# A recurrence over image tokens: r spread by VectorE transposes, and half of the columns with block borders 32 steps later

**Trace summary.** One profiled execution on the slowest core, in us unless ns is written; L12 is line 12 of the kernel. 1 busy time (PEld: TensorE's weight loads), 2 busy tenths in 40 slices (PEclk: granted clock), 3 DMA queues, 4 the chain that ended last, 5 costly groups with the idle time before them and its releaser, 6 DMA issues. The chain is left out here.

```text
span 5008.8 us, 147380 instructions
## 1 busy us (share of the span) xinstructions
PE 4815.9 (96%) x38766; PEld 4482.7 (89%) x38766; DVE 3924.7 (78%) x13465; ACT 3895.2 (78%) x10328; POOL 3783.8 (76%) x5133
## 2 busy tenths in 40 slices
PE   7899999999999999999999999999987999999996
PEld 6799999999999999999999999999876999999995
DVE  7899999999999999999999989999864444444442
ACT  5688888888888888888888888888874666666664
POOL 5688888888888888888888878888772667666664
PEclk9999999999999999999999999999998999999998
DMA  2355555555555555555555555555475788988896
GB/s 59 91 151 148 146 149 146 148 146 148 147 148 146 149 146 144 150 144 150 143 151 144 150 143 151 143 151 150 133 196 217 183 244 251 237 227 244 242 252 152
DMA packets 1692439, 821.25 MB, mean 164 GB/s; under 512 B 1095328, under 2 KB 1623584, under 8 KB 1689936
## 3 DMA queue, kind: packets, MB, share of 16 engines
q1 hardware_dynamic: 1690528, 816.80, 58.0%
q10 hardware_dynamic: 1584, 0.79, 0.1%
HBM read 413.17 MB, written 270.01 MB: 136 GB/s over the span
## 5 line engine op out<-in xcount | busy, mean ns | idle before, releaser
L502 POOL TENSOR_TENSOR x_t<-x_t,y 128x512 f32<-128x512 f32 x512 | 770.4, 1528 | 426.3 <-ACT y L436 426.3
L436 ACT ACTIVATE y<-bank,zbias 128x128 f32<-128x128 f32 x2112 | 775.7, 367 | 391.2 <-PE bank L402 258.3
L458 DVE TENSOR_TENSOR th_t<-x_t,bank 128x512 f32<-128x512 f32 x528 | 529.6, 1045 | 646.1 <-PE bank L373 564.6
L402 PE MATMUL bank<-y,VT 128*128 128x128 f32 x4216 | 869.2, 289 | 10.8 <-issue 10.1
L380 PE MATMUL bank<-th_t,WzT 128*128 128x128 f32 x4224 | 807.2, 277 | 12.3 <-DVE th_t L458 12.0
L662 PEld LDWEIGHTS bank<-WqT,xh 128*128 128x128 f32 x4096 | 538.7, 192 | 245.3 <-issue 245.3
L402 PEld LDWEIGHTS bank<-y,VT 128*128 128x128 f32 x4216 | 671.5, 189 | 59.6 <-issue 13.0
L805 ACT ACTIVATE onT<-bank,orstd 128x128 f32<-128x128 f32 x1920 | 547.3, 368 | 139.9 <-POOL orstd L897 139.1
L380 PEld LDWEIGHTS bank<-th_t,WzT 128*128 128x128 f32 x4224 | 636.9, 193 | 20.3 <-DVE th_t L458 20.1
L787 ACT ACTIVATE thT<-bank,srstd 128x128 f32<-128x128 f32 x1920 | 547.3, 368 | 80.9 <-POOL srstd L878 51.4
L919 POOL TENSOR_TENSOR rstd<-veps,minus_half 128x4 f32<-128x4 f32 x512 | 530.8, 1037 | 76.2 <-POOL veps L915 1.2
(11 more groups left out here) (150 smaller groups left out, 11335.3 us busy)
## 6 DMA issues: line engine op xcount, KB each, us to landing
xin<-in_x SPq DMA_DIRECT2D x512, 256.0 KB, 2.9
qin<-q_image SPq DMA_DIRECT2D x512, 256.0 KB, 2.7
x2in<-in_x SPq DMA_DIRECT2D x512, 256.0 KB, 2.9
x_scratch<-x1o SPq DMA_DIRECT2D x1024, 128.0 KB, 2.1
out<-x_t SPq DMA_DIRECT2D x256, 512.0 KB, 6.5
r_t<-r_scratch SPq DMA_DIRECT2D x51, 32.0 KB, 2.2
r_scratch<-rS SPq DMA_DIRECT2D x3, 256.0 KB, 21.0
r_scratch<-rS ACTq DMA_DIRECT2D x3, 256.0 KB, 21.4
```

Source lines behind the costliest of these rows:

```text
L402: pe.matmul(z_b[c][g % 2][:, u * CC:(u + 1) * CC], VT[:], last, start=False, stop=(u == GS - 1), skip_group_check=True).then_inc(pre_ps[c], 1)
L436: act.activation(y[c][:, g % RING, u, :], z_b[c][g % 2][:, u * CC:(u + 1) * CC], ACT.Sigmoid, bias=zbias[:]).then_inc(y_sb[c], 1)
L458: dve.tensor_tensor(th_t[c][:, g % 2].rearrange("p u (x q) -> p u x q", x=XP), x1_t[q][:, c * CC:(c + 1) * CC, h * GS:(h + 1) * GS].rearra ...
L502: pool.tensor_tensor(dst, dst, y[c][:, g % RING, :, :].rearrange("p u (x q) -> p q x u", x=XP), ALU.add).then_inc(slot_free[c], 1)
```

**Old kernel.**

| | before |
|---|---|
| time, median of 3 (lowest to highest) | 5005.75 us (5003.59 to 5006.83) |
| profiled execution, its own time | 5010.61 us |
| profiled execution, span | 5008.8 us |
| busy over the span: TensorE, VectorE, ScalarE, GpSimd | 4815.9, 3924.7, 3895.2, 3783.8 us |
| first product that spreads r, last sigmoid done | at 3789.2 us, at 4964.4 us |
| r scratch, from the issue of its last store to landing | 19.2 us |
| reload of a 128x256x64 tile (8 MB), issue to landing, median in the recurrence | 23.2 us |

**Reference program.**

```python
# x: (16, 128, 128, 128) float32, b images, 128 channels, 16384 positions
x = x + conv(ln_c(x))                  # linear attention, 4 heads; output normalised over channels
t = to_tokens(x)                       # (16, 16384, 128)
u = ln_t(t)                            # (t - mean) * r, r one number for each token
Wx = einsum('bti,hi->bth', u, W)
Wx = (Wx - mean) * rsqrt(var + 1e-5) * gamma + beta     # over all tokens
def step(y, wx_t):
    y = sigmoid(wx_t + y @ V.T)
    return y, y
ys = scan(step, zeros, Wx over the 16384 tokens)
x = from_tokens(t + ys)
```

**Patch.** r is kept in float32 and transposed once by TensorE into a scratch laid out by 32 columns. A block's part of it is loaded to each of the four groups of 32 partitions. For each group and half VectorE transposes 32x32 squares of a broadcast view of it into PSUM, which puts each column's r on all 128 partitions. There are four banks for this where two were. The products with `pick` are gone. The x1 tiles are now four, one pair for each half, and the second half's tiles are shifted by 32 steps against the blocks, so its store, reload and first use fall half a block later. At a block's border TensorE now issues the next group's WzT products between the VT products, as it does inside a block. The image stage stores the second eight images in three pieces a chunk, two of them 32 steps long.

```diff
@@ scratch and tiles
-    r_s = nc.dram_tensor("r_scratch", (3, NB, XP, T, COLS // XP), BF16).ap()
+
+
+    x1_s = [nc.dram_tensor(f"x1_scratch{c}", (NB, C, CC, T), F32).ap() for c in range(2)]
+
+    r_s = nc.dram_tensor("r_scratch", (NB, Q, COLS // Q, T), F32).ap()
-        pick = sb("pick", [C, NG, C], BF16)
-        r_t = [sb(f"r_t{p}", [C, XP, GS, COLS // XP], BF16) for p in range(2)]
+
+        r_t = [sb(f"r_t{p}", [C, COLS // Q, T]) for p in range(2)]
...
@@ r: stored once, loaded for each block
-            dst = r_s.rearrange("e (i k) x t q -> e k t i (x q)", k=ST // T)
-            for e in range(3):
-                eng.wait_ge(r_split, e + 1)
-                for k in range(half, ST // T, 2):
-                    eng.dma_start(dst[e, k], rS[k * T:(k + 1) * T, e]).then_inc(r_st, 16)
+            for i in range(C // Q):
+                dst = r_s[:, :, half * (CC // Q) + i, :].rearrange("k q t -> q k t")
+                eng.dma_start(dst, rT[i * Q:(i + 1) * Q, half].rearrange("q (k t) -> q k t", t=T)).then_inc(r_st, 16)
...
-        x1_t = [sb("x1_t0", [C, COLS, T])]
+        x1_t = [[sb("x1_t00", [C, CC, T]), None], [sb("x1_t10", [C, CC, T]), None]]
...
+        for c in range(2):
+            x1_t[c][1] = sb(f"x1_t{c}1", [C, CC, T])
...
-        r_b = [bank[5], bank[6]]
-        out_v = out.rearrange("b c (j k t) -> k c b j t", k=NB, t=T)
+        r_b = [[bank[5], bank[0]], [bank[6], bank[7]]]
...
+        def place(c, p, g):
+
+            if c == 0:
+                return p, g
+            return (p, g + NG // 2) if g < NG // 2 else (1 - p, g - NG // 2)
...
-                src = r_s[:, bass.ds(blk, 1)].rearrange("e o x (g u) q -> e g (o x) (u q)", u=GS)
-                for e in range(3):
-                    sp.dma_start(r_t[p][e * NG:(e + 1) * NG].rearrange("g x u q -> g x (u q)"), src[e]).then_inc(r_in[p], 16)
+                for i in range(C // Q):
+                    sp.dma_start(r_t[p][i * Q:(i + 1) * Q], r_s[bass.ds(blk, 1)].rearrange("o q i t -> (o q) i t")).then_inc(r_in[p], 16)
...
+                def reload(c, blk, p, stored):
+                    sp.wait_ge(out_st[c][p], stored * 16 * (B // 2))
+                    settle(sp)
+                    load_x1(sp, c, blk, p)
...
+                with sp.Fori(0, NB // 2 - 2) as k:
+                    late_block(2 * k + 1, 1)
+                    reload(1, 2 * k + 3, 1, turns + k + 1)
+                    early_block(2 * k + 1, 1)
+                    loads_r(2 * k + 3, 1, start + (2 * k + 2) * NG)
+                    reload(0, 2 * k + 3, 1, turns + k + 1)
...
@@ TensorE
+                            if g + 1 < n or ahead:
                                 z_piece(g + 1, u, c)
-                            if u == 1 and (g + 2 < n or ahead and g + 2 == n):
-                                r_piece(g + 2, c)
-                if ahead:
-                    for u in range(GS):
-                        for c in range(2):
-                            z_piece(n, u, c)
-                    for c in range(2):
-                        r_piece(n + 1, c)
...
@@ VectorE
+                def widen(g, c):
 
...
+                        dve.wait_ge(r_in[q], 16 * (C // Q) * (loaded if q == p else loaded + 1 - p))
+                    if not isinstance(group, int) or group + g > 1:
+                        dve.wait_ge(th_ok[c], group + g - 1)
+                    dve.transpose(r_b[c][g % 2][:], r_t[q][:, c * (CC // Q):(c + 1) * (CC // Q), h * GS:(h + 1) * GS]
+                                  .rearrange("p i u -> p u i").unsqueeze(3).to_broadcast([C, GS, CC // Q, Q])).then_inc(r_wide[c], 1)
...
+                def scale(g, c):
...
                     if not isinstance(group, int) or group + g > 1:
                         dve.wait_ge(z_done[c], group + g - 1)
-                    dve.tensor_tensor(th_t[c][:, g % 2].rearrange("p u (x q) -> p u x q", x=XP),
-                                      x1_t[q][:, c * CC:(c + 1) * CC, h * GS:(h + 1) * GS].rearrange("p (q x) u -> p u x q", x=XP),
-                                      r_b[c][:, 0:GS * CC].rearrange("p (u x q) -> p u x q", u=GS, x=XP),
-                                      ALU.mult).then_inc(th_ok[c], 1)
+                    dve.wait_ge(r_wide[c], group + g + 1)
+                    dve.tensor_tensor(th_t[c][:, g % 2], x1_t[c][tile][:, :, h * GS:(h + 1) * GS].rearrange("p q u -> p u q"),
+                                      r_b[c][g % 2][:].rearrange("p (u q) -> p u q", u=GS), ALU.mult).then_inc(th_ok[c], 1)
+
+                def turn(g, c):
+
+                    if c == 0:
+                        widen(g, 1)
+                    elif g + 1 < n or ahead:
+                        widen(g + 1, 0)
+                    scale(g, c)
...
@@ image stage, x1 stores
-                for k in range(nb):
-                    sp.dma_start(x1_s[c % IPM * nb + k, :, bass.ds(b * J + SG * (c // IPM), SG), :], src[:, k]).then_inc(x1_st[c % 4], 16)
...
+                    sp.dma_start(x1_s[1][blk, :, cols, T // 2:T], src[:, :, 0:T // 2]).then_inc(done, 16)
+                    sp.dma_start(x1_s[1][blk + 1, :, cols, :], src[:, :, T // 2:T // 2 + T]).then_inc(done, 16)
+                    sp.dma_start(x1_s[1][(blk + 2) % NB, :, cols, 0:T // 2], src[:, :, T // 2 + T:ST]).then_inc(done, 16)
...
@@ between the stages, VectorE and TensorE
-            for e in range(3):
-                dve.tensor_copy(rS[:, e], rP[:]).then_inc(r_split, 1)
-                dve.wait_ge(r_split, e + 1)
-                if e < 2:
-                    chain(dve.tensor_tensor(rP[:], rP[:], rS[:, e], ALU.subtract))
...
+            r_from = r_all[:].rearrange("p (h q i s) -> p h i q s", h=2, i=IPM, s=SG)
+            for half in range(2):
+                dve.tensor_copy(rP[:, half].rearrange("p i (q s) -> p i q s", s=SG), r_from[:, half]).then_inc(r_perm, 1)
...
+            for half in range(2):
+                pe.wait_ge(r_perm, half + 1)
+                for i in range(IPM):
+                    t = pe.transpose(r_banks[half][i // 4][:, i % 4 * C:(i % 4 + 1) * C], rP[:, half, i, :], ident[:])
+                    if i % 4 == 3:
+                        t.then_inc(rT_ps, 1)
```

More of the change, by code:

```diff
@@ L31 @@
 F32 = mybir.dt.float32
-BF16 = mybir.dt.bfloat16
 I32 = mybir.dt.int32
@@ L51 @@
 CONTRACT = 1.01
+Q = 32
 HEAD = 8
@@ L67, in build @@
     assert J % SG == 0 and IPM % 4 == 0 and ST % T == 0 and SG % XP == 0 and NB % 2 == 0 and CC * GS <= 512
-    assert 3 * NG <= C and WARM % 2 == 0
+    assert WARM <= NG // 2
+    assert B % 2 == 0 and ST == 2 * T and NB % 4 == 0
+    assert WARM % 2 == 0 and CC % Q == 0 and CC == C and C == 4 * Q and XP == 1
     assert NC > FIRST + 8 and NC % 8 == 0 and B >= 4 and B % 2 == 0
-    x1_s = nc.dram_tensor("x1_scratch", (NB, C, COLS, T), F32).ap()
-    r_s = nc.dram_tensor("r_scratch", (3, NB, XP, T, COLS // XP), BF16).ap()
+    x1_s = [nc.dram_tensor(f"x1_scratch{c}", (NB, C, CC, T), F32).ap() for c in range(2)]
+    r_s = nc.dram_tensor("r_scratch", (NB, Q, COLS // Q, T), F32).ap()
     x_v = x.rearrange("b c (m s n) -> b c m s n", s=SG, n=SEG)
@@ L120, in build @@
         x1_st = [sem(f"x1_st{i}") for i in range(4)]
-        r_perm, r_split, r_st, r_zero, pick_ok = (sem(s) for s in ("r_perm", "r_split", "r_st", "r_zero", "pick_ok"))
+        r_perm, rT_ps, rT_sb, r_st = (sem(s) for s in ("r_perm", "rT_ps", "rT_sb", "r_st"))
         bn_c, bn_ps, bn_var, bn_veps, bn_rstd, bn_w, bn_wps, bn_done = (
@@ L127, in build @@
         r_in = [sem(f"r_in{p}") for p in range(2)]
-        x1_in = [sem(f"x1_in{p}") for p in range(2)]
-        out_st = [sem(f"out_st{p}") for p in range(2)]
+        x1_in = [[sem(f"x1_in{c}{p}") for p in range(2)] for c in range(2)]
+        out_st = [[sem(f"out_st{c}{p}") for p in range(2)] for c in range(2)]
         start_ok = [sem(f"start_ok{c}") for c in range(2)]
-        r_ps = [sem(f"r_ps{c}") for c in range(2)]
+        r_wide = [sem(f"r_wide{c}") for c in range(2)]
         th_ok = [sem(f"th_ok{c}") for c in range(2)]
@@ L160, in build @@
         zeros = sa("zeros", [C, 2 * (C + 1)])
-        rP = sa("rP", [C, IPM, COLS])
-        rS = sa("rS", [C, 3, IPM, COLS], BF16)
+        rP = sa("rP", [C, 2, IPM, CC])
+        rT = sa("rT", [C, 2, SEG])
         cov = sa("cov", [C, C + 1])
@@ L306, in build, with load_x1 @@
-        out_v = out.rearrange("b c (j k t) -> k c b j t", k=NB, t=T)
+        r_b = [[bank[5], bank[0]], [bank[6], bank[7]]]
+        out_v = out.rearrange("b c (j n) -> c b j n", n=SEG)
         SWEEP = NB * NG
         y0 = [yb[:].rearrange("p (x b j) -> p x b j", x=XP, j=J // XP) for yb in y_start]
-        def load_x1(sp, blk, p):
-            sp.dma_start(x1_t[p][:], x1_s[bass.ds(blk, 1)].rearrange("o c s t -> (o c) s t")).then_inc(x1_in[p], 16)
+        def load_x1(sp, c, blk, p):
+            sp.dma_start(x1_t[c][p][:], x1_s[c][bass.ds(blk, 1)].rearrange("o c s t -> (o c) s t")).then_inc(x1_in[c][p], 16)
@@ L327, in scan_dma, with loads_r @@
             with sp.Fori(0, sweeps) as w:
```

(173 more changed lines are left out.)

11 lines of the change are left out of this document (3 added, 8 removed).

**Forecast.** The prediction took TensorE to set the recurrence's pace, with the DMA as next limit at 65 us a block. It summed 5006 - 80 (blocks) - 10 (end) - 3 (store of r) = 4913 us, 8 times in 10 within 4860 to 4975 us.

**Outcome.** Change in run time: -1.7%.

| | before | after |
|---|---|---|
| time, median of 4 (lowest to highest) | 5005.9 us (5003.6 to 5006.8) | 4919.8 us (4918.6 to 4922.2) |
| ratio to before, 95% interval | | 0.9829 (0.9812 to 0.9846) |
| profiled execution, its own time and span | 5010.6, 5008.8 us | 4918.6, 4916.7 us |
| first VT product to end of the last add | 3796.1 to 4967.4 us | 3793.3 to 4876.6 us |
| from there to the end | 41.4 us | 40.1 us |

The 92 us between the spans lie in the recurrence: 1171.3 us before, 1083.3 us after, 88 us less. The start of the recurrence is 3 us earlier, of which 2.2 us are the image stage's last statistics (3754.6 us for 3756.8), and the tail 1 us shorter. The image stage is as it was: from 1000 to 3000 us TensorE ran 16232 records before and 16263 after, at a DMA share of 0.52 and 0.53.

What follows compares the result with a forecast made beforehand.

Steps and rivals of the forecast that it cites:

- TensorE sets the pace of the block before: Recurrence, steady stretch: TensorE busy 984 of 1003 us, 4.2 us a group, some 67.5 us of a 70.0 us block.
- the other 2.5 us: Block border: the next group's WzT products run in a lump and VectorE waits for the x tile, 2.5 us a block.
- VectorE has room for two transposes: Recurrence group: two transposes of about 0.6 us each bring VectorE to 3.3 us, still under TensorE's 3.78.
- The fear that the transpose into PSUM would cost over 1.2 us: Recurrence: at two cycles an element or more VectorE needs 4.6 us a group, total about 5060 us; chance of slower 0.08.
- The DMA is the next limit, 65 us a block: Recurrence block: stores 41.6 us up to the reload's issue, reload 23.2 us, 65 us in a row, taken as block time.
- 60.5 us for TensorE: Recurrence block without r products and with the border like the inside: TensorE needs 16 x 3.78 = 60.5 us.
- The end saves 10 us: After the last add: of 41 us of stores, a quarter of the two tiles has left already, saving about 10 us.
- The store of r saves 3 us: Start of recurrence: r's store loses its three-part split on VectorE, some 8 us, mostly hidden behind the tile load: 3 us.
- The sum: Whole kernel: savings of 80 us in blocks, 10 at the end and 3 at r's store, 5006 to 4913 us.
- The 5 us a block: Recurrence: each block falls from 70.0 to 65 us; sixteen blocks save 16 x 5 = 80 us.

**Why the prediction was right, and where its reasons were not.**

**The main cause of the outcome.** The kernel is 86 us faster because the shift lets one half's tile be stored and reloaded while the other half's is in use, where before the whole tile's store, reload and use followed in one row. With the shift alone undone the kernel took 4995.9 us against 4919.8 with it, 76 of the 86 us. The relief of TensorE had to come with it: by its own work the old block took TensorE at least 67.5 us, more than the 66.8 us of the new block, and the relief without the shift brought only 22 us. The shift in the old kernel, without the relief, was not run. The kernel is no faster than that because the shifted half's stores are slow: the same stores at multiples of 256 bytes gave 4856.0 us.

**TensorE sets the pace of the block before: right, but a second limit lay directly behind it.** The prediction read this from TensorE's 984 busy us of 1003 and from the 4.2 us of a group, and put the other 2.5 us to the border. Three lines of the timeline before, at a border, VectorE's and TensorE's:

```profile
4113.62 2.00 DVE L458 TENSOR_TENSOR th_t<-x_t,bank 128x512 f32<-128x512 f32 x2 [5.70 <-DMA x_t<-x_scratch]
4112.39 3.73 PE L402 MATMUL bank<-y,VT 128*128 128x128 f32 x16
4115.95 1.95 PE L380 MATMUL bank<-th_t,WzT 128*128 128x128 f32 x16
```

VectorE waited 5.70 us for the reloaded tile, but its two scalings were done at 4115.62, and TensorE came to the products that need them at 4115.95, without a gap. From 3860 to 4900 us its WzT products waited 9.4 us in all for scaled tiles, 0.7 us at the most. So the tile arrived just in time. One turn of a tile is 41.6 us from the first store to the reload's issue, 23.2 us for the reload, and 76.1 us from there to the tile's next store (4184.2 to 4260.3), in which its 16 groups run: 140.9 us for two blocks. The prediction looked at TensorE and did not ask how much room this turn had; it had none. With all r products left out of the old kernel, 0.45 us a group or 119 us in all, the kernel took 4986.8 us, 22 us less: blocks of 62.6 and 78.4 us in turn, still 141 us for two. By the first two parts of the turn and by 7.2 us less work in the third it should have been some 134 us (an estimate). The rest is TensorE's clock: after a wait of 4.54 us for the scaled tile it ran some 16 us at 1.2 GHz, and its mean granted clock was 0.95 there, 1.00 before.

**VectorE has room for two transposes: right.** Forecast 0.6 us each and 3.3 us a group; measured 714 ns a record, 0.62 to 0.65 us by starts, and 3.2 us a group of 3.78. The fear that the transpose into PSUM would cost over 1.2 us did not come true. The time put beside that fear, 5060 us, does not follow from its own terms either: 0.4 us a group, 264 times, is 106 us, and with 13 us gained at the edges that is about 5099 us.

**The DMA is the next limit, 65 us a block: right in kind, near in size by luck.** It measured 66.8 us. The prediction took the old store and reload of one tile, 65 us in a row, as the time of a block. In either kernel that row is only a part of a tile's turn over two blocks, and bounds no block by itself. What the new queue does is carry both halves' stores and reloads with hardly a gap; its limit is the rate of the stores, 192 GB/s for the shifted half and 214 for the other. The prediction gave the shifted stores no price: they begin 128 bytes beside a multiple of 256. That and what hangs on it costs 63.8 us; without it the block is 61.2 us, the engines' own pace, where the prediction had put 60.5 us for TensorE. The border, to which the prediction gave 2.5 us, is worth less: with the next block's WzT products in a lump again the kernel with the stores at multiples of 256 bytes took 20.5 us more, 1.3 us a border, and the kernel after itself took 4917.5 us, no more than its 4919.8. The Trainium skill, page "DMA: Bandwidth & Descriptors", section "How a descriptor splits into AXI transactions", says that a transaction has to begin at a 256-byte boundary, by which 256 bytes begun 128 beside one need two transactions for one; it says so of reads, and the stores here agree in kind, 192 for 214 GB/s.

**The end saves 10 us: wrong.** It measured 1.3 us (40.1 us for 41.4). A quarter less was left to store, 6.3 MB for 8.4, but in as many packets, 33044 for 33024: the last piece of the second half is 32 steps long, so its packets are 128 bytes and not 256. Two windows of the kernel after, behind its last add (the last two columns are the DMA share and GB/s):

```profile
4884.00:4892.00 8.00, 0.00 (x0) 0.00 (x0) 0.00 (x0) 0.00 (x0) 0.00 (x0) 0.50 1.04 214
4900.00:4908.00 8.00, 0.00 (x0) 0.00 (x0) 0.00 (x0) 0.00 (x0) 0.00 (x0) 0.50 0.80 108
```

The first half's last 4 MB go at 214 GB/s, the 2 MB behind them at 108, and take as long. The term that failed is the one that scaled the tail with the bytes. It was not the full queue: with the second half's other stores at multiples of 256 bytes, where the queue stood nearly empty ahead of the last block's stores (a share of 0.26 from 4808 to 4816 us), the tail was still 39.7 us. With half of all stores left out it fell to 20.4 us.

**The store of r saves 3 us: too much.** The recurrence starts 2.8 us earlier, but 2.2 of them were won ahead of it; the new way through r itself is 0.6 us shorter. The prediction had the way through r mostly hidden behind the tile loads. In the new kernel ScalarE's issue of the r stores stands 16.4 us in the chain, where the old one had 19.2 us for its store to land; that both wait for the tile loads is likely (344 GB/s move from 3760 to 3795 us), but no run shows it.

**The sum** of 93 us stands against 86 measured. Between the profiled runs it is 88 us for the recurrence (80 forecast for the blocks), 1 for the end (10) and 3 for the start (3). That it came so near is luck. The 5 us a block were forecast for all 16 blocks. By GpSimd's adds a block took 70.6 us in the mean before. After, four blocks run at the engines' own pace, 61.2 us, ahead of the queue falling behind, and save 38 us; the eleven behind them take 66.9 us, save 3.7 us each and 41 in all; 9 us are won by the end of the first block.

**What to carry to other kernels.**

An engine busy for 98% can set the pace and still be worth little to relieve, when a buffer's turn of store, reload and use is as long: add up the turn from the DMA queue's issues, over as many blocks as there are buffers, and compare the two first. When a double-buffered stream is bound by such a turn, shifting one half of the buffers by half a period fills the queue. Look at where its stores then begin: half of a 64-step block is 128 bytes, and that gave back some 64 us of what could have been won. Price the tail by its packets and not by its bytes: 2 MB in packets of 128 bytes took as long as 4 MB in packets of 256. And when a relieved engine is TensorE, look at its granted clock as well: the waits that the relief leaves bring it down.

**What the runs showed of the hardware that was not expected.**

Stores of 256-byte packets to DRAM went at 214 to 218 GB/s at multiples of 256 bytes and at 192 GB/s 128 bytes beside them, while the packets' own time rose from a share of 1.03 to 1.37. Stores of 128-byte packets, at the kernel's end, went at 108 GB/s.

The timeline of TensorE in the kernel after, at a wait for a tile (in brackets the idle time before):

```profile
4199.66 0.49 PE L411 MATMUL bank<-th_t,WzT 128*128 128x128 f32 x2 [1.32 <-DVE th_t L487]
...
4201.19 0.80 PE L411 MATMUL bank<-th_t,WzT 128*128 128x128 f32 x2 [0.82 <-DVE th_t L487]
4201.78 0.64 PE L429 MATMUL bank<-y,VT 128*128 128x128 f32 x2
4202.21 0.63 PE L411 MATMUL bank<-th_t,WzT 128*128 128x128 f32 x2
4202.64 0.63 PE L429 MATMUL bank<-y,VT 128*128 128x128 f32 x2
```

In the kernel after, TensorE waited 1.32 us for a tile up to 4199.66 us and 0.82 us up to 4201.19 us, and then started its products 0.43 us apart for 3 us, where 0.22 us is usual: the granted clock was 0.61 from 4200 to 4204 us. A single wait of 2.21 us, up to 4168.29 us, was followed by one of 1.00 from 4168 to 4172 us. The Trainium skill, page "TensorE: Matmul & The Clock Gate", Part 1, describes a clock that halves when the array has been idle and returns with activity; the trace agrees, and shows besides that the clock fell behind two waits of about 1 us and, in this one instance, not behind a longer one. Over the 890 us the granted clock was 1.00 with aligned stores, 0.98 in the kernel after and 0.94 with the shift undone, so such waits cost more than their own time.
